# Two attentions on one core: the order of score products, value products and maxima jobs on TensorE

**Profiler page.** One profiled execution on the slowest core, in us unless ns is written; L12 is line 12 of the kernel. 1 busy time (PEld: TensorE's weight loads), 2 busy tenths in 40 slices (PEclk: granted clock), 3 DMA queues, 4 the chain that ended last, 5 costly groups with the idle time before them and its releaser, 6 DMA issues.

```text
span 904.7 us, 17669 instructions
## 1 busy us (share of the span) xinstructions
PE 727.1 (80%) x7091; PEld 285.0 (32%) x7097; DVE 704.8 (78%) x1221; ACT 575.9 (64%) x1111; POOL 138.8 (15%) x290
## 2 busy tenths in 40 slices
PE   4675999999999877877654899999999999985474
PEld 4332334334333333333320122222222222323353
DVE  7568877797778554776679999999999999764556
ACT  1231677767776755666530699899999989894131
POOL 5131000000000223222130000000000000113402
PEclk9975999999999996899875799999999999998668
DMA  9490011011100000000831001101011000000001
GB/s 282 142 263 32 4 38 39 13 28 37 39 4 3 3 1 1 0 1 3 230 106 46 2 3 37 38 2 38 3 38 24 16 4 2 3 1 1 1 1 46
DMA packets 25549, 35.67 MB, mean 39 GB/s; under 512 B 5705, under 2 KB 12580, under 8 KB 25124
## 3 DMA queue, kind: packets, MB, share of 16 engines
q1 hardware_dynamic: 25468, 34.55, 13.9%
HBM read 20.52 MB, written 14.02 MB: 38 GB/s over the span
## 4 chain that ended last, share of the span: by engine, by line
DVE 52%; PE 29%; ACT 8%; POOL 5%; issue 4%; DMA 1%; SPq 0%; POOLq 0%; ACTq 0%; another core or an unknown queue 0%; DVEq 0%
DVE nmax L1019 23%; DVE nmax_far L1019 19%; PE ps L1371 6%; PE ps L1343 4%; PE ps L1318 3%; ACT probs L766 3%; PE ps L1288 2%; POOL rstd L523 1%; PE ps L1395 1%; PE ps L1615 1%; PE ps L1352 1%; PE ps L1582 1%; PE ps L1625 1%; ACT arena L839 1%; DMA OS<-masks_in 1%
## 5 line engine op out<-in xcount | busy, mean ns | idle before, releaser
L766 ACT ACTIVATE probs<-ps 128x512 f32<-128x512 f32 (+1 forms) x832 | 437.7, 579 | 146.1 <-PE ps L1343 84.9
L1019 DVE TENSOR_REDUCE nmax<-ps 128x2 f32<-128x1024 f32 (+3 forms) x256 | 283.6, 1119 | 37.5 <-PE ps L1324 21.7
L1371 PE MATMUL ps<-probs,Vx 128*9 128x256 f32 x3328 | 249.5, 376 | 5.4 <-ACT OS L755 3.8
L1019 DVE TENSOR_REDUCE nmax_far<-ps 128x2 f32<-128x1024 f32 (+2 forms) x192 | 207.6, 1081 | 1.2 <-PE ps L1318 1.2
L1318 PE MATMUL ps<-TK,TQ 48*128 48x512 bf16 (+3 forms) x896 | 169.1, 382 | 45.8 <-DVE nmax L1019 24.4
L1343 PE MATMUL ps<-TQ,TK 51*128 51x512 bf16 (+3 forms) x896 | 160.9, 367 | 8.1 <-ACT probs L766 3.8
L1343 PEld LDWEIGHTS ps<-TQ,TK 51*128 51x128 bf16 x896 | 41.3, 93 | 163.1 <-ACT probs L766 143.0
L1371 PEld LDWEIGHTS ps<-probs,Vx 128*9 128x9 f32 x3328 | 51.3, 88 | 123.6 <-issue 64.5
L565 POOL TENSOR_TENSOR nmax<-nmax,zeros 128x16 bf16<-128x16 f32 x32 | 7.0, 220 | 494.2 <-DVE nmax L1025 426.9
L1318 PEld LDWEIGHTS ps<-TK,TQ 48*128 48x128 bf16 x896 | 44.5, 95 | 98.5 <-DVE nmax L1019 46.2
L1324 PE MATMUL ps<-half_bf 64*128 64x128 bf16 x512 | 37.6, 231 | 0.0
(11 more groups left out here) (225 smaller groups left out, 782.1 us busy)
## 6 DMA issues: line engine op xcount, KB each, us to landing
stack<-arena SPq DMA_DIRECT2D x8, 768.0 KB, 4.4
TQ<-stack SPq DMA_DIRECT2D x32, 192.0 KB, 3.6
TK<-stack SPq DMA_DIRECT2D x32, 192.0 KB, 4.5
stack<-arena SPq DMA_DIRECT2D x8, 512.0 KB, 4.7
stack<-arena SPq DMA_DIRECT2D x8, 256.0 KB, 3.2
arena<-down_in SPq DMA_DIRECT2D x1, 1536.0 KB, 6.5
X<-x_in SPq DMA_DIRECT2D x2, 512.0 KB, 5.1
TMP<-rope_in SPq DMA_DIRECT2D x1, 1024.0 KB, 9.3
```

What stands on the lines that cost most here:

```text
L766: act.activation(probs[:, s % 2, j, 0:width], ps[:, second_bank(L, n, s, j), 0:width], ACT.Exp, scale=SCALE).then_inc(exps, 1)
L1019: dve.tensor_reduce((nmax, nmax_far)[half][:, par, qt // 4, :, col], ps[:, at:at + 2, 0:plan.keys(jj)], AX.X, ALU.max, negate=True)\
L1371: ins = pe.matmul(ps[32 * j:32 * j + VW, VALUE_BANK, q0:q1], Vx[:, n, kt, j, :], probs[:, s % 2, j, off:off + q1 - q0], start=(first and p ...
```

**Old kernel.**

| | before |
|---|---|
| median of 3 runs (lowest to highest) | 906.53 us (906.33 to 911.42) |
| profiled execution: own time / span | 906.52 / 904.7 us |
| mean granted TensorE clock, share of full | 0.908 |
| TensorE busy | 727.1 us (80%) |
| VectorE busy | 704.8 us (78%) |
| ScalarE busy | 575.9 us (64%) |
| chain that ended last | DVE 52%, PE 29%, ACT 8%, POOL 5%, issue 4% |

**Task.**

```python
# layer 0, causal
scores = jnp.einsum('bhqd,bhkd->bhqk', q, k) * scale
scores = jnp.where(causal[None, None], scores, -jnp.inf)
att = jax.nn.softmax(scores, axis=-1)
y = jnp.einsum('bhqk,bhkd->bhqd', att, v)
# layer 1, not causal
scores = jnp.einsum('bqhd,bkhd->bhqk', q, k)
attn = jax.nn.softmax(scores, axis=-1)
ctx = jnp.einsum('bhqk,bkhd->bqhd', attn, v)
```

**Modification.** In each half step the product with the values comes directly behind the scores, and the maxima jobs come last. No instruction is added or taken away; VectorE's and ScalarE's programs stay.

```diff
                         scores(n, s, 0)
+                        if parts == 2:
+                            times_values(m, i, 0)
                         for jj in beside[:(len(beside) + 1) // 2]:
                             first_job(n + 1, jj)
-                        if parts == 2:
-                            times_values(m, i, 0)
                         scores(n, s, 1)
+                        if parts:
+                            times_values(m, i, parts - 1)
                         for jj in beside[(len(beside) + 1) // 2:]:
                             first_job(n + 1, jj)
-                        if parts:
-                            times_values(m, i, parts - 1)
                         for what, m in plan.turned(n, s):
                             (max_rows if what[:3] == "max" else out_rows)(m, int(what[3]))
```

**After the run.** New time over old: 1.0204, so slower.

| | before | after |
|---|---|---|
| median (lowest to highest), 4 runs each | 906.92 us (906.33 to 911.42) | 926.33 us (923.24 to 930.95) |
| ratio, 95% interval | | 1.0204 (1.0169 to 1.0239) |
| profiled execution: own time / span | 906.52 / 904.7 us | 927.99 / 926.2 us |
| mean granted clock | 0.908 | 0.910 |
| TensorE / VectorE / ScalarE busy, us | 727.1 / 704.8 / 575.9 | 730.3 / 710.4 / 575.6 |

What follows compares the result with a forecast made beforehand. No engine was thought able to absorb a new wait in attention 1 (VectorE busy 117.36 of 120 us). 112 steps x 0.25 = 28 us there, at most 39, and about 1 in attention 0 gave 935 us, range 917 to 949.

Steps and rivals of the forecast that it cites:

- The direction and the mechanism in attention 1: Attention 1: the job sat in an existing wait and would join the loop between second scores; slower by over 1%, chance 0.80.
- The size of the loop: Attention 1, second scores to second scores: 2.25 us before, 2.50 after, at most 2.60, with the first job inside.
- The 0.18: Attention 1: 0.18 us from the exponentials to the values' product, counted as a part of the loop.
- already tight to 0.03: Attention 1, before: scores to exponential takes 0.42 us where ScalarE waits, 0.39 in the loop, so the loop has 0.03 spare.
- 28 were forecast: Attention 1's loss: 7 x 16 = 112 steps at 0.25 us each, 28 us, at most 39.
- About 1 us was forecast: Attention 0's loss: half steps have up to two jobs and take longer than the loop, so about 1 us.
- the silent one: Attention 0: unstated assumption under the loss of about 1 us, that only waits for exponentials could be exposed.
- The way to the other side: Attention 0 loses ScalarE's 1.74 us wait per group (12 us), attention 1's job hides: 894 us; faster by over 1%, chance 0.07.

**Why the prediction came out as it did.**

The median was forecast at 935 us with a range of 917 to 949; 926.33 was measured, 2.0% slower than 906.92 (ratio 1.0204, interval 1.0169 to 1.0239). The main cause is that the maxima jobs now stand behind the values' product, and that costs in two ways of about equal size. First, the job no longer covers the product's waits for ScalarE (for the last exponential of the step before, and once a group for the copy of an output), and instead lies behind that product on the way to the next scores. In attention 1 that loop takes 2.33 us a step, more than the 2.27 us of VectorE that set the pace before. With shorter exponentials the changed kernel's groups got 1.12 us shorter in attention 1 and 0.46 in attention 0, which over seven groups each is 11.1 us. Second, where VectorE has nothing queued, above all behind a finished output's transpose, the next job is now behind scores and values: 0.69 us a group in each attention (in attention 1 what stayed with the shorter exponentials, in attention 0 what went when outputs were transposed ahead of the jobs), 9.7 us. Together that is 20.7 us of the 21.4 by which the fourteen groups grew.

**The direction and the mechanism in attention 1: right.** It was argued that the job sat in a wait that exists anyway, and would be added to the loop from one step's second scores to the next's. Two runs show it. With the whole change and exponentials of 384 columns instead of 512 a group took 39.65 us and not 40.77, and the steady step fell to 2.18; with VectorE's reductions cut to 384 keys the step stayed at 2.33. With the new order in the first halves alone, where this wait is, the step was 2.33 too and a group took 40.78 us (before 38.96).

**The size of the loop: too large.** The forecast step was 0.42 (scores to exponential) + 1.13 (two exponentials) + 0.18 + 0.55 (product) + 0.22 (job) = 2.50 us. The first three, scores to product, took 1.55 and not 1.73. The 0.18 had been read as the delay from the last exponential to the product, because the row named ScalarE as the releaser. In that row the product started exactly when the job before it was through, 0.32 after the job's start: the wait was over before, and the 0.18 held slack.

**What it was compared with: wrong step.** The loop before was called "already tight to 0.03" at 2.25 us, and every microsecond added to it was priced in full. It wasn't what set the time: TensorE's steps were 2.18 us where it ran freely, and a group of 38.96 us is VectorE's work almost without a gap (it is busy 38.08 us of one; the 32 reductions of 1.134 are 36.3). A longer loop only counts from where it passes VectorE's 2.27. So 0.06 us a step came and not 0.25, and 7 x 1.81 = 12.7 us in attention 1 where 28 were forecast. Most of the 1.81 us was not in the forecast at all: 0.50 came once a group at the copy of an output, where two reductions stand 1.63 us apart and not 1.13, and 0.66 were two waits of VectorE behind outputs. With shorter exponentials the 0.50 and the 0.06 a step went, 1.12 in all, and the two waits stayed.

**Attention 0: missed.** About 1 us was forecast, because its half steps are longer than the loop; 7 x 1.24 = 8.7 us came (a group took 30.68 us and not 29.44). The step that failed is the silent one, that only exponentials could be exposed. The transposes are waits as well: at the end of a second half the product had covered most of TensorE's wait for VectorE (0.18 us of it was left open). Now the transpose stands right behind the job and waits 0.73 us in the open, and behind it come scores and a product, so that VectorE lacks a job for 0.61 us. In VectorE's rows of one group the 1.24 us are 0.32 at the group's start, 0.13 further on, 0.64 behind the finished output and 0.14 behind the maxima's transpose. With outputs transposed ahead of the second half's jobs a group took 29.99 us and not 30.68, 0.69 less; with shorter exponentials 30.22, 0.46 less, mostly at the start; with the old order in steps 0 and 1 alone 30.41, 0.27 less. What shorter exponentials would have given before the change was not run.

**The way to the other side didn't come.** It was that in attention 0 ScalarE's wait of 1.74 us behind an output would go, as scores follow jobs directly, and that the kernel would get faster. The wait grew to 2.50 us, since the scores behind a transpose wait for all that the transpose waits for.

The two misses have opposite signs (15 us too much, 8 too little). That the median lies in the range is in part luck: the total is nearer than either of its terms. In the two profiled executions chance helped once more: the attentions and what lies between them lost 25.6 us, and the unchanged code behind them was 4.1 us shorter, at a granted clock of 0.77 and not 0.73.

The Trainium skill, on its page "PSUM — Partial Sum Buffer" (section "Engine vs sequencer instructions"), states that matmuls start and complete in program order. This case's trace agrees for the starts: where a product waits for the copy of an output, it starts 1.04 us behind its scores, not 0.31 or 0.47, and the job that needs nothing from it starts 0.55 later still.

Two runs with a part of the change were slower than the whole in attention 1: with the new order in second halves only a group took 41.89 us, with the new order away from the transposes 42.04. VectorE's rows show where: behind a transpose it gets one job and the next 1.74 us later, so that two reductions start 1.74 and not 1.14 us apart, four times a group in the first and three times in the second (2.4 of 2.93 and 1.8 of 3.08 us). That this distance is the cause is read from the rows; no run changed it alone. In attention 0 the new order in first halves only took 32.53 us a group where the granted clock was 1.00, 3.1 more than before and 1.9 more than the whole change; VectorE's waits for jobs grew at five places of the group by 0.16 to 0.87 us.

**What to carry to other kernels.**

On an engine that works in order, put filler work between the trigger of a wait and what waits, and list all waits of the loop, those for transposes and copies too, not only the most frequent one. Before a loop is priced, find what sets the pace now: a longer loop costs only what it takes beyond that, here 2.33 against VectorE's 2.27 us and not against its own 2.25. Where a producer feeds a consumer through two banks, look at the distance from job to job where the consumer has run dry, and not at the average: jobs 0.51 and 1.82 us apart in turn gave a group of 40.78 us where the near one came second behind a transpose, and jobs 0.67 and 1.74 apart one of 41.89 where the far one did. And half a change can cost more than the whole: here 3.5 to 3.7% against 2.0%.

**What the runs showed of the hardware.**

A row's releaser is the last of several events and doesn't say that the instruction waited for it: before the change, from 540 to 780 us, TensorE's weight loads for scores show 70.6 us of idle time put down to the exponentials, while TensorE's products were busy 229.91 of these 240 us. A pair of products of 512 columns on 48 or 51 rows takes TensorE 0.22 us ahead of another such pair, and 0.31 to 0.32 ahead of a product on all 128 rows, and 0.55 pass from a product to what follows, in either order of the kernel and at a granted clock of 1.00, so that reordering left the sum of a half step at 1.09 us.
